# Context values projected ahead of the feed-forward stage, and NF4 codes decoded by six curves and six combining instructions

**Profiler page.** The page is one execution under the profiler, slowest core; times in us unless marked ns, Lnnn a source line. Parts: engine busy times, 40 slices in busy tenths (PEclk is TensorE's granted clock), DMA queues, the critical chain, the costliest instruction groups (busy, mean ns, idle before and its releaser), DMA issues.

```text
span 1053.1 us, 14607 instructions
## 1 busy us (share of the span) xinstructions
PE 924.0 (88%) x4247; PEld 449.0 (43%) x4248; DVE 831.1 (79%) x1497; ACT 644.4 (61%) x910; POOL 216.8 (21%) x146
## 2 busy tenths in 40 slices
PE   1269998998897997899999999999999886899998
PEld 1134443443343454445454544545454433344443
DVE  6999999999986455587878788787878866777676
ACT  5458777777863556776667676767766842433331
POOL 0000000000000002544444444444444630000000
PEclk9679999999998998999999999999999998999999
DMA  7622423223210102977677766677568880223211
GB/s 261 219 60 60 120 60 105 74 73 106 60 33 7 61 1 31 192 130 157 138 153 155 148 126 157 130 163 145 120 114 160 189 221 8 91 91 114 95 30 40
DMA packets 221586, 115.83 MB, mean 110 GB/s; under 512 B 203632, under 2 KB 203632, under 8 KB 221552
## 3 DMA queue, kind: packets, MB, share of 16 engines
q1 hardware_dynamic: 221552, 115.41, 45.9%
HBM read 64.01 MB, written 1.05 MB: 62 GB/s over the span
## 4 chain that ended last, share of the span: by engine, by line
issue 62%; POOL 18%; PE 15%; DVE 3%; ACT 1%; DMA 0%; POOLq 0%; SPq 0%; DVEq 0%; ACTq 0%
POOL arena L406 18%; PE psum L662 15%; ACT arena L412 1%; DMA arena<-wo 0%; DVE arena L1368 0%; POOLq L405 0%; DVE arena L1289 0%; DVE bn L1020 0%; DVE arena L1374 0%; SPq L344 0%; DVE arena L1294 0%; DVE arena L1412 0%; DVE arena L1032 0%; DVE arena L1378 0%; ACT arena L644 0%
## 5 line engine op out<-in xcount | busy, mean ns | idle before, releaser
L662 PE MATMUL psum<-arena 128*128 128x512 f16 x2640 | 606.5, 383 | 65.8 <-DVE arena L1112 19.4
L662 PEld LDWEIGHTS psum<-arena 128*128 128x128 f16 (+1 forms) x2640 | 255.0, 98 | 388.9 <-issue 87.4
L406 POOL TENSOR_TENSOR arena<-arena 128x768 f16<-128x768 f32 x128 | 215.3, 1682 | 640.7 <-ACT arena L412 640.7
L412 ACT ACTIVATE arena<-arena 128x768 f16<-128x768 f32 (+2 forms) x212 | 193.0, 925 | 91.9 <-DVE arena L1374 68.8
L609 ACT ACTIVATE arena<-psum,neg_max,rq_now 128x768 f32<-128x768 f32 x128 | 126.7, 990 | 116.7 <-DVE neg_max L1271 114.2
L438 ACT ACTIVATE arena<-arena,factor_b 128x1536 f32<-128x1536 int32 x98 | 153.9, 1572 | 71.2 <-DVE arena L1054 69.4
L1054 DVE SCALAR_TENSOR_TENSOR arena<-arena 128x768 f32<-128x768 f32 x196 | 175.8, 952 | 1.7 <-ACT arena L438 1.2
L1262 DVE TENSOR_REDUCE row_max<-psum 128x1 f32<-128x768 f32 x128 | 122.1, 954 | 67.5 <-PE psum L865 67.3
L864 PE MATMUL psum<-arena 128*128 (+1 forms) x384 | 133.4, 383 | 2.7 <-ACT arena L609 2.6
L710 PE MATMUL psum<-arena 128*128 128x512 f32 x224 | 102.0, 609 | 11.6 <-DVE arena L1172 8.2
L412 ACT ACTIVATE arena<-psum 128x512 f32 (+3 forms) x126 | 71.5, 584 | 66.1 <-PE psum L662 45.3
(11 more groups left out here) (118 smaller groups left out, 600.5 us busy)
## 6 DMA issues: line engine op xcount, KB each, us to landing
arena<-experts SPq DMA_DIRECT2D x20, 768.0 KB, 4.4
arena<-codes SPq DMA_DIRECT2D x14, 768.0 KB, 5.0
arena<-absmax SPq DMA_DIRECT2D x28, 384.0 KB, 6.9
arena<-wq SPq DMA_DIRECT2D x8, 1024.0 KB, 6.1
arena<-wo SPq DMA_DIRECT2D x16, 512.0 KB, 4.7
arena<-ctx SPq DMA_DIRECT2D x2, 1024.0 KB, 11.6
arena<-ctx_t SPq DMA_DIRECT2D x1, 2048.0 KB, 17.5
arena<-wv SPq DMA_DIRECT2D x1, 2048.0 KB, 21.9
```

Source lines behind the costliest of these rows:

```text
L406: pool.tensor_tensor(lo, probs[n % 2], hi, ALU.subtract).then_inc(probs_split, 1)
L412: nc.scalar.activation(o, i, ACT.Copy, scale=scale).then_inc(done, 1)
L662: m = nc.tensor.matmul(o, lhs(a, k), rhs(b, k), start=first and n == 0, stop=last and n == total - 1)
```

**Old kernel.**

| | before |
|---|---|
| median of 3 runs | 1054.78 us (1054.49 to 1057.74) |
| profiled execution | 1055.5 us, span 1053.1 us |
| PE busy | 924.0 us (88%) |
| DVE busy | 831.1 us (79%) |
| ACT busy | 644.4 us (61%) |
| squares on ACT (L438) | 98 x 1572 ns |
| factors on DVE (L1054) | 196 x 952 ns |

**Task.**

```python
def dequant_nf4(q, absmax, shape):
    w = NF4_CODE[q.reshape(-1)]          # 16 levels, codes 0..15
    w = w.reshape(-1, BLOCK) * absmax[:, None]
    return w.reshape(shape)
...
g = jnp.einsum('bsh,mh->bsm', x, Wg)
u = jnp.einsum('bsh,mh->bsm', x, Wu)
h = jax.nn.silu(g) * u
return jnp.einsum('bsm,hm->bsh', h, Wd)   # M = 1792
...
kv = jnp.concatenate([context, latents], axis=1)
k = (kv @ Wk).reshape(...)                # then rms_norm over each head of 128
v = (kv @ Wv).reshape(...)
...
x = x + _L0_xattn_ref(_layernorm(x), ctx_4096, ...)
x = x + _L0_ffn_ref(_layernorm(x), ...)
x = x + _L1_xattn_ref(_layernorm(x), ctx_4096, ...)
x = x + _L1_ffn_ref(_layernorm(x), ...)
```

**Change tried.** Three things are done. The decode is another formula: six curves on ScalarE (five squares and one absolute value, some of them curves of a curve) and six combining instructions on VectorE, each in two halves; the buffers of the curves are one of each kind. All eight tiles of context values are projected ahead of the feed-forward stage, and their loads come first. Keys of a tile are projected in its pair, and copied, normalised and transposed in the next one.

```diff
+CURVE_ORDER = tuple(CURVES)          # a, b, aa, bend, b1, b0
+FIRST_ORDER = ("a", "bend", "aa", "b", "b1", "b0")
...
 # order of the loads
+            sp.dma_start(ctxT32, ctx_t.rearrange("(k p) n -> p k n", p=P)).then_inc(ctxT_loaded, 16)
+            sp.dma_start(wv32, wv.rearrange("(k p) n -> p k n", p=P)).then_inc(wv_loaded, 16)
             sp.dma_start(x_res, x.rearrange("(t p) n -> p t n", p=P)).then_inc(x_loaded, 16)
...
 # ScalarE: curves
+                last_reader = {"a": 1, "aa": 2, "b": 3, "bend": 4, "b1": 5}
+                for j in which:
+                    name = order[j]
+                    if name == "a":
                         act.wait_ge(codes_loaded[b], 16 * (i + 1))
+                    if name in last_reader and (not isinstance(u, int) or u > 0):
+                        act.wait_ge(terms_combined, 2 * TERMS * (u - 1) + 2 * last_reader[name])
...
+                    nc.scalar.activation(target[name], source[name], ACT.Abs if name == "bend" else ACT.Square, scale=CURVES[name][0],
+                                         bias=curve_b[:, f:f + 1]).then_inc(curves_ready, 1)
...
 # ScalarE: a pair
                 if n > 0:
-                    squares(i, 0, range(0, 2))
+                    curves(i, 0, range(0, 3))
+                    activate_gate(2 * i - 1)
+                    curves(i, 0, range(3, NC))
+                    copy_keys(i - 1)
+                curves(i, 1, range(0, 2))
+                if n > 0:
                     norm_keys(i - 1)
-                    values_hi(i, ctx_values(0, i), (KV0, KV1))
-                    squares(i, 0, range(2, 4))
-                    activate_gate(2 * i - 1)
-                    squares(i, 0, range(4, 5))
+                curves(i, 1, range(2, 3))
+                activate_gate(2 * i)
+                curves(i, 1, range(3, 4))
+                if n > 0:
                     keys_hi(i - 1, ctx_keys(0, i - 1), (KV0, KV1))
-                    squares(i, 0, range(5, NF))
-                squares(i, 1, range(0, 3))
-                if n > 0:
-                    copy_keys(i)
-                squares(i, 1, range(3, 4))
-                activate_gate(2 * i)
-                squares(i, 1, range(4, NF))
+                curves(i, 1, range(4, NC))
...
 # TensorE: gate and up, a pair
-                pe.wait_ge(factors_applied, 2 * NF * (u + 1))
+                pe.wait_ge(terms_combined, 2 * TERMS * (u + 1))
...
                 gate_up(2 * i, 0)
-                pe.wait_ge(k_copied, 2 * i + 2)
-                project_values(i + 1, ctx_rows(i + 1), (KV0, KV1), 0)
+                if not isinstance(i, int):
+                    pe.wait_ge(k_copied, 2 * i)
+                    transpose_keys(i - 1, (KV0, KV1))
                 down(2 * i, 0)
-                project_values(i + 1, ctx_rows(i + 1), (KV0, KV1), 1)
                 gate_up(2 * i + 1, 1)
...
+                project_keys(i, ctx_rows(i))
                 down(2 * i + 1, 1)
...
-                project_keys(i + 1, ctx_rows(i + 1))
...
 # VectorE: terms, a pair
+                o, in0, scalar, in1, op0, op1, curve = (
+                    (bend_buf, bend_buf, BEND_FLOOR, a_buf, ALU.max, ALU.add, "bend"),
+                    (bend_buf, aa_buf, AA_FLOOR, bend_buf, ALU.max, ALU.add, "aa"),
+                    (w, b1_buf, B1_SHIFT, acc, ALU.add, ALU.mult, "b0"),
+                    (w, bend_buf, SUM_SHIFT, w, ALU.add, ALU.mult, None),
+                    (w, b1_buf, B1_FLOOR, w, ALU.max, ALU.add, None),
+                    (w, w, LAST_SHIFT, absmax_buf, ALU.add, ALU.mult, None))[d]
+                if curve is not None:
+                    dve.wait_ge(curves_ready, NC * u + order.index(curve) + 1)
...
+                    norm = key_rms(i - 1)
+                    for d in range(TERMS):
+                        combine_term(i, 0, d)
+                        if d == 3:
                             activate(2 * i - 1, 1)
+                        if d == 4:
+                            for _ in range(6):
+                                next(norm)
+                    run(norm)
+                for d in range(TERMS):
+                    combine_term(i, 1, d)
+                    if d == 3:
                         activate(2 * i, 0)
+                    if d == 4 and n > 0:
+                        keys_lo(i - 1, ctx_keys(0, i - 1), ctx_keys(1, i - 1), (KV0, KV1))
```

More of the change, by code:

```diff
@@ L35 @@
 RSQRT_SEED = 1597463007.0
[L39 to L45, removed]
+NF4_LEAD = 0.04431173950433731
+CURVES = {"a": (0.4937722086906433, -5.309763431549072), "b": (0.08440053462982178, -0.05798076465725899),
+          "aa": (0.038366686552762985, 1.9168097972869873), "bend": (-4.777763843536377, 31.831178665161133),
+          "b1": (2.26967453956604, -1.2204375267028809), "b0": (0.17016060650348663, -0.5538099408149719)}
+CURVE_ORDER = tuple(CURVES)
+FIRST_ORDER = ("a", "bend", "aa", "b", "b1", "b0")
+BEND_FLOOR, AA_FLOOR, B1_SHIFT, SUM_SHIFT, B1_FLOOR, LAST_SHIFT = (
+    29.719388961791992, 4.17850399017334, -4.134634017944336, -18.059783935546875, 1.2400245666503906, 17.505857467651367)
+NC = len(CURVES)
+TERMS = 6
 UNIT = 3 * D
@@ L267, in due, with accumulator @@
             return g * TT + s
+        def accumulator(u):
+            return w0[0] if isinstance(u, int) and u == 0 else acc_buf
         def flat(v):
@@ L393, in _ @@
             pool.memset(combine[:, :, 0:SHARED], INV).then_inc(consts_ready, 1)
-            for f, (b, _) in enumerate(NF4_FACTORS):
-                pool.memset(factor_b[:, f:f + 1], b).then_inc(consts_ready, 1)
+            for f, (_, b) in enumerate(CURVES.values()):
+                pool.memset(curve_b[:, f:f + 1], b).then_inc(consts_ready, 1)
             step.wait()
@@ L416, in _ @@
             nc.scalar.activation(warm[:, :], ones[:, :], ACT.Silu)
+            act.wait_ge(ctxT_loaded, 16)
+            for k in range(KD):
+                copy(ctxT[0][:, k, :], ctxT32[:, k, :], 1.0, ctxT_hi)
+            act.wait_ge(wv_loaded, 16)
+            for k in range(KD):
+                copy(w_v[0][:, k, :], wv32[:, k, :], WSCALE, wv_hi)
             act.wait_ge(quant_ready, 1)
@@ L427, in _, with curves @@
                 nc.scalar.activation(xn[:, t, :], xn[:, t, :], ACT.Identity, scale=qp[:, 0:1], bias=quant_in[:, 1:2]).then_inc(x_affine, 1)
-            ctx_to_quants(1)
-            def squares(i, b, factors):
+            def curves(i, b, which):
                 u = 2 * i + b
-                for f in factors:
-                    if f == 0:
-                        act.wait_ge(codes_loaded[b], 16 * (i + 1))
-                    wait_past(act, factors_applied, 2 * (NF * u + f - 1))
-                    nc.scalar.activation(square_buf[(NF * b + f) % 2], code_buf[b], ACT.Square, scale=0.25,
-                                         bias=factor_b[:, f:f + 1]).then_inc(squares_ready, 1)
+                order = FIRST_ORDER if isinstance(u, int) and u == 0 else CURVE_ORDER
+                acc = accumulator(u)
+                source = {"a": code_buf[b], "b": code_buf[b], "bend": code_buf[b], "aa": a_buf, "b1": acc, "b0": acc}
+                target = {"a": a_buf, "b": acc, "bend": bend_buf, "aa": aa_buf, "b1": b1_buf, "b0": acc}
+                last_reader = {"a": 1, "aa": 2, "b": 3, "bend": 4, "b1": 5}
+                for j in which:
+                    name = order[j]
+                    if name == "a":
+                        act.wait_ge(codes_loaded[b], 16 * (i + 1))
+                    if name in last_reader and (not isinstance(u, int) or u > 0):
+                        act.wait_ge(terms_combined, 2 * TERMS * (u - 1) + 2 * last_reader[name])
+                    if name == "b" and isinstance(u, int) and u == 1:
+                        act.wait_ge(ln_transposed, KD)
+                    if name == "aa":
+                        act.wait_ge(curves_ready, NC * u + order.index("a") + 1)
+                    if name in ("b1", "b0"):
+                        act.wait_ge(curves_ready, NC * u + order.index("b") + 1)
+                    f = CURVE_ORDER.index(name)
+                    nc.scalar.activation(target[name], source[name], ACT.Abs if name == "bend" else ACT.Square, scale=CURVES[name][0],
+                                         bias=curve_b[:, f:f + 1]).then_inc(curves_ready, 1)
             def activate_gate(u):
@@ L495, in _ @@
                 copy(x_qT[:, k, :], bank[4 + k][:, 0:TOK // 2].bitcast(bf16), 1.0, x_qT_ready)
[L496 to L504, removed]
+            values_hi(2, ctx_values(0, 2), VALUE_BANKS[2])
+            curves(0, 0, range(2, NC))
+            for z in (3, 4):
+                values_hi(z, ctx_values(0, z), VALUE_BANKS[z])
             act.wait_ge(wk_loaded, 16)
@@ L507, in _ @@
                 copy(w_k[0][:, k, :], wk32[:, k, :], WSCALE, wk_hi)
[L508 to L512, removed]
+            values_hi(5, ctx_values(0, 5), VALUE_BANKS[5])
             for k in range(0, KD, 2):
@@ L515, in _ @@
```

(141 more changed lines are left out.)

138 lines of the change are left out of this document (58 added, 80 removed).

**After the run.** The edit cost 4.5% of the run time.

The changed kernel takes 1102.96 us (median of 4 runs, 1099.71 to 1103.88) against 1054.63 us of the kernel before: a ratio of 1.0448, 95% interval 1.0417 to 1.0478. It is slower by 48 us. Its profiled execution took 1102.57 us with a span of 1100.5 us.

A forecast was written before the change was run, and what follows sets the result against it. The prediction took a chain through ScalarE's order, leaving VectorE idle, as the bound: a later first gate and pairs of 42 us put unit 13's gate 38 us later, giving 1093 us, range 1072 to 1114.

The forecast's parts named there:

- The busy time of VectorE falls, and it does not decide.: Feed-forward stage: VectorE's busy time falls to an estimated 28 us, but the order makes a chain in which it idles.
- The wait between units: gate, silu, `bend` 5.9 us, and 7.7 us where the keys are normalised.: Feed-forward stage: VectorE idles 5.9 us between units (gate 3.6, silu 0.6, curve 1.6, handovers), 7.7 within a pair.
- A pair of 42 us, with `down` slowed by the clock.: Feed-forward stage: period of 41.5 us, taken as 42 since TensorE idles about 8 us before one `down` per pair.
- The first gate near 79 us.: Front: context and value weights load first, delaying x about 14 us, partly filled; first gate near 79 instead of 73.95.
- where 350 was forecast: Feed-forward stage: unit 13's gate starts near 97.5 + 6 x 42 = 350 us instead of 312, 38 us later.
- Attention and experts untouched.: After the feed-forward stage: attention and experts stay as they were, with no time added there.
- The strongest way to the other side: latency hidden, a pair near 30 us, 1018 us.: Feed-forward stage: gate latency is hidden, a pair runs at busy time near 30 us, about 1018 us; faster given 0.08.
- The single buffers: Rival in the experiments: one buffer per curve makes VectorE and ScalarE wait; reordered pair stays above 38 us, no chance given.
- the front with its earlier loads: Rival in the experiments: earlier loads, value projections and clock are the loss; reordered time 1095 to 1110 us, no chance given.

**Why the prediction was right, and where a term was off.**

The main cause of the 48 us is the order of ScalarE's instructions in the feed-forward stage, not their work. The last term of a unit on VectorE starts its gate on TensorE; the silu of that gate stood on ScalarE ahead of the curve `bend` of the next unit, and that unit's first term on VectorE needs `bend`. In the odd unit of a pair the normalising of the keys stood ahead of it as well. So VectorE waited 88.3 us for curves, where it had waited 1.2 us for squares in its factors, and a pair of units took 40.9 us instead of 36.6, though VectorE's work in it had shrunk. With nothing changed but the places of the silu, of the keys' normalising and of the keys' copy in ScalarE's stream, the changed kernel took 1053.89 us instead of 1102.96, which is 0.9971 of the kernel before (0.9934 to 1.0007). And with the silu put ahead of the squares in the old kernel, that one went from about 1058 to 1152.81 us.

- *The busy time of VectorE falls, and it does not decide.* Right. In 40 us of the stage VectorE fell from 37.95 to 25.81 us, which is 26.4 us a pair where 28 was estimated.
- *The wait between units: gate, silu, `bend` 5.9 us, and 7.7 us where the keys are normalised.* The mechanism was right. From the last term's end to the next first term it was 6.6 and 7.2 us. The even one was longer since the gate itself started late, behind a slow `down`.
- *A pair of 42 us, with `down` slowed by the clock.* It measured 40.95 in the steady stretch. In every pair the even unit's `down` waited about 8 us for the silu's product and then took 5.55 to 5.80 us, where the odd unit's took 3.70 at the most, and the granted clock of the stage was 0.87 instead of 0.96 to 1.00. The Trainium skill, TensorE: Matmul & The Clock Gate, section HAM oscillation, tells of a loop in which the wait for a transfer slows the array anew in each turn. The trace agrees in that the slow `down` came back in every pair; the wait here was for VectorE.
- *The first gate near 79 us.* A term that was too small: it came at 84.47, and unit 1 at 104.71 instead of 97.5. TensorE itself was late: it worked on the last two value tiles from 74.11 until the gate began, while the second layernorm had ended at 64.1, so at the gate the moved values, and not the later layernorm, were the bound. From there to unit 1 it took 20.2 us instead of 18.4, since VectorE's wait for `bend` (4.65 us) stood there too. This 7 us at unit 1 and the pair, which was 1.1 us too long six times over, cancelled, and unit 13 came at 350.23 where 350 was forecast. That agreement is partly luck.
- *Attention and experts untouched.* A term that was left out: from the last gate to the end 8.9 us were added. Of these 4.0 lie ahead of the sum of the unit outputs, where a key projection of 5.34 us now stands ahead of the last `down` in place of transposes of 1.04; about 1.7 more lie ahead of attention, and 3.2 in attention, where nothing shows a cause (the experts took as long as before); runs of one and the same kernel differ by more than that (the kernel before: 1052.48 to 1061.72 beside the experiments). With this term the forecast of 1093 would have been about 1102.
- *The strongest way to the other side: latency hidden, a pair near 30 us, 1018 us.* It did not come about in the changed kernel; with ScalarE's stream reordered the pair came down to 32.8 us, and the time to 1053.89 us, not to 1018. Busy time was not reached there either: the key tile is projected behind the odd unit's gate, and its rms stands ahead of the even unit's last term, which then waits up to 4.4 us. The late front and the end of the stage stay as well. So what the change saves in the stage, once the order lets it, is about 20 us between the first and the last gate (217.3 us instead of 237.8), and the front and the end of the stage took back 9.7 and about 6. The 5 us that are left are near the 3.8 between the medians, 1053.89 and 1057.72 of the kernel before beside it; a gain is not shown, as the ratio's interval reaches 1.0007. These marks are of an execution of 1061.39 us, the slowest of seven: from attention's first exponential to the end it took 655.2 us instead of 643.8, with unchanged code, and no run shows why.

Two rivals fell. The single buffers are not the cause: they were as single in the reordered kernel, whose waits for curves were 13.1 us. The Trainium skill, Perfetto Trace Analysis, section Optimization Strategy, says that the same gap coming back on the engine that should be busy can mean that there is not enough room for the next tile, the count of buffers among it. Here a gap of 6 to 7 us came back in every unit, and the order of another engine's stream made it. And the front with its earlier loads explains 10.5 of the 47.4 us by which the profiled span grew, not the rest: with ScalarE's stream reordered the first gate came as late, at 83.62, and the loss was gone.

The copy's place alone was not tried, so its share of the 49 us is open: moving the silu alone gave 23 us, the normalising alone 18 us.

**What to carry to other kernels.**

When work is taken off the engine that sets the pace, look at which instructions had covered a round trip through other engines: here four old squares stood ahead of the silu and hid gate and silu, and the shorter decode had its first term wait for a curve behind it. In an engine that runs in order, put what the pacing engine needs next ahead of everything that waits for that engine's last result. And when one link is taken out of a loop, look for the next path of nearly the same length; two moves saved 23 and 18 us alone, and 49 us with a third.

**What the runs showed of the hardware.**

In the changed kernel TensorE ran `down` in 3.70 us after a wait of 1.21 us and in 5.80 us after 8.14, in every pair of the steady stretch, with the same operands in shape and type. The granted clock was 1.00 over the first (199.8 to 203.5 us) and 0.63 over the second (221.8 to 227.4). The slow `down` then pushed the next gate back by about 0.9 us (its terms were done at 226.44, it began at 227.34). One more clock effect was not expected: in the kernel with all three moved, gate and up took 8.8 us instead of 7.13 in four of the six later even units, after waits of 2.85 to 3.30 us (a granted clock of 0.80 over one of them, 187.8 to 196.5 us, and 1.00 over the next gate). The wait just ahead does not decide it by itself: with the keys' normalising alone moved, the same gate took 8.83 us after a wait of 2.05 us in one pair and 7.13 us after 2.05 in another.
